# The last sequence's attention with two sets of score banks, exponentials and turned tiles in turn

**Profiler page.** The page is one execution under the profiler, slowest core; times in us unless marked ns, Lnnn a source line. Parts: engine busy times, 40 slices in busy tenths (PEclk is TensorE's granted clock), DMA queues, the critical chain, the costliest instruction groups (busy, mean ns, idle before and its releaser), DMA issues.

```text
span 2739.7 us, 54077 instructions
## 1 busy us (share of the span) xinstructions
PE 2575.7 (94%) x18304; PEld 2151.3 (79%) x18304; DVE 1642.4 (60%) x3945; ACT 1420.1 (52%) x3749; POOL 678.6 (25%) x1147
## 2 busy tenths in 40 slices
PE   5799999999999964999999999999999999999997
PEld 4566676676667642899999999999888888888885
DVE  6799999999999964634444443454443444444444
ACT  5688888888888862211112111123555555555554
POOL 1222222222222211323222222322221222222211
PEclk9899999999999977999999999999999999999998
DMA  4444444444444535311121211141111111111111
GB/s 151 94 95 100 93 98 97 100 92 96 99 93 96 93 63 144 105 69 69 54 84 54 77 56 74 61 150 66 47 54 38 54 54 46 46 46 54 46 38 39
DMA packets 335273, 211.06 MB, mean 77 GB/s; under 512 B 275568, under 2 KB 291952, under 8 KB 335216
## 3 DMA queue, kind: packets, MB, share of 16 engines
q1 hardware_dynamic: 335216, 210.34, 28.8%
HBM read 92.84 MB, written 50.33 MB: 52 GB/s over the span
## 4 chain that ended last, share of the span: by engine, by line
PE 56%; DVE 2%; issue 1%; ACT 1%; DMA 0%; POOL 0%; DVEq 0%; SPq 0%; POOLq 0%
PE AG L156 35%; PE Y L156 13%; PE XT L1314 3%; PE O L1337 2%; PE XT L1324 2%; PE XT L131 1%; DVE parts L1658 1%; DVE xhat L123 1%; PE Y L131 1%; PE O L1347 0%; DVE turned L185 0%; ACT stage L1554 0%; DMA stage<-in_ff_w_dram 0%; DVE mid_parts L1715 0%; POOL base L1870 0%
## 5 line engine op out<-in xcount | busy, mean ns | idle before, releaser
L156 PE MATMUL AG<-h_parts,up 128*128 128x256 f32 x6144 | 778.6, 284 | 13.4 <-DVE down L1639 10.1
L156 PEld LDWEIGHTS AG<-h_parts,up 128*128 128x128 f32 x6144 | 762.6, 192 | 26.0 <-issue 10.9
L599 ACT ACTIVATE e<-S,bias,qk_scale 128x256 f32<-128x256 f32 x1024 | 562.9, 569 | 113.5 <-POOL bias L805 113.5
L1522 ACT ACTIVATE gate<-AG,cols_pack 128x256 f32<-128x256 f32 x256 | 121.6, 475 | 668.8 <-PE AG L156 668.3
L1885 POOL TENSOR_TENSOR mid_parts<-mid_act,mid_parts 128x256 fp32r<-128x256 f32 x256 | 199.9, 781 | 1078.9 <-DVE mid_parts L1715 1078.9
L156 PE MATMUL Y<-down,mid_parts 128*128 128x512 f32 x1536 | 403.6, 399 | 0.0
L1708 DVE SCALAR_TENSOR_TENSOR mid_act<-AG,cols_pack,gate 128x256 f32<-128x256 f32 x256 | 123.4, 482 | 422.9 <-ACT gate L1522 421.9
L701 DVE TENSOR_REDUCE negmax<-S 128x4 f32<-128x1024 f32 x256 | 302.5, 1218 | 60.5 <-PE S L499 60.5
L156 PEld LDWEIGHTS Y<-down,mid_parts 128*128 128x128 f32 x1536 | 271.9, 189 | 68.7 <-issue 22.6
L719 DVE TENSOR_SCALAR pq<-e,rsum 128x256 uint16<-128x256 f32 x1024 | 292.1, 348 | 15.7 <-DMA pT<-pq 3.0
L147 PE MATMUL PJ<-w_a_wo,oT 128*128 128x512 f32 x512 | 239.4, 612 | 3.6 <-ACT oT L608 2.7
(11 more groups left out here) (125 smaller groups left out, 3411.4 us busy)
## 6 DMA issues: line engine op xcount, KB each, us to landing
stage<-in_ff_w_dram SPq DMA_DIRECT2D x48, 256.0 KB, 4.9
x_in<-in_x_dram SPq DMA_DIRECT2D x16, 512.0 KB, 3.9
ctx_in<-in_ctxT_dram SPq DMA_DIRECT2D x16, 512.0 KB, 3.6
mid_dram<-x SPq DMA_DIRECT2D x16, 512.0 KB, 2.7
own<-mid_dram SPq DMA_DIRECT2D x16, 512.0 KB, 3.3
own<-in_ctx_dram SPq DMA_DIRECT2D x16, 512.0 KB, 3.4
h_dram<-h3T SPq DMA_DIRECT2D x16, 512.0 KB, 2.6
k_dram<-own SPq DMA_DIRECT2D x16, 512.0 KB, 2.7
```

The lines of the kernel that those rows point to most:

```text
L156: last = nc.tensor.matmul(acc, lhs(l), rhs(r), start=(start and i == 0), stop=(stop and i == 2))
L599: nc.scalar.activation(e[:, g % E_BUFS, i, :], S[g % 2][:, i // 2, i % 2, :], ACT.Exp, bias=bias[:, g % 2, i:i + 1], scale=qk_scale[:, ph. ...
L1522: nc.scalar.activation(gate[:, f % 2, :], AG[f % 2][:, TOK:2 * TOK], ACT.Gelu, bias=ff_b1[:, c:c + 1]).then_inc(gate_done, 1)
```

**Starting point.**

| what | before |
|---|---|
| median of 3 runs | 2741.57 us (2741.06 to 2742.34) |
| the profiled execution's own time | 2741.51 us |
| its span | 2739.7 us |
| TensorE busy over the span | 94% |
| ScalarE busy over the span | 52% |
| VectorE busy over the span | 60% |
| last feed-forward sum (L1784) in the chain of waits, start | 2689.58 us |
| first scores of the last sequence (L1314), start | 2709.92 us |

**Computes.**

```python
q = (h @ Wq.T + bq).reshape(B, Qlen, H, dqk).transpose(0, 2, 1, 3)
...
scores = jnp.einsum('bhqd,bhkd->bhqk', q, k) / jnp.sqrt(jnp.float32(dqk))
probs = jax.nn.softmax(scores, axis=-1)
ctx = jnp.einsum('bhqk,bhkd->bhqd', probs, v)
ctx = ctx.transpose(0, 2, 1, 3).reshape(B, Qlen, H * dv)
return hidden_states + ctx
```

**Change tried.** The last sequence alone (s = B - 1) gets a second set of everything that a pair holds: score banks (AG), exponentials (in `h3T`), turned tiles (in `base`) and negated maxima. Pairs 0 and 2 use the first set, pairs 1 and 3 the second. The waits look one pair further back. The order on the engines changes too: TensorE makes the scores of pairs 0 and 1, turns both, then does product 0, scores 2, product 1, scores 3, turns pairs 2 and 3, and ends with their products. ScalarE makes the exponentials of two pairs and then copies the turned tiles of both. VectorE takes the maxima of pair 1 ahead of the result of the sequence before.

```diff
@@ -1135,7 +1135,7 @@
             turned4T = turned4[:].rearrange("p (k n) -> p k n", k=KC)
             parts4 = sb(both_halves, "parts4", [P, 2, KC, TOK], F32R)
             own = [sb(both_halves, f"own{i}", [P, 1024]) for i in range(4)]
-            negmax4 = sb(both_halves, "negmax4", [P, 2, TT])
+            negmax4 = sb(both_halves, "negmax4", [P, 2, 2, TT])
             sums4 = sb(both_halves, "sums4", [P, TT, H1])
             rsum4 = sb(both_halves, "rsum4", [P, TT, H1])
             AG = [ps(both_halves, f"AG{i}", [P, 512]) for i in range(2)]
@@ -1155,8 +1155,23 @@
                 W2 = ("Wq",) if attends else ("Wk", "Wv")
                 w2 = {n: w_late[i] for i, n in enumerate(W2)}
                 if attends:
-                    e4 = stage[:, 0, :].rearrange("p (s t n) -> p s t n", s=2, t=TT)
-                    p4T = stage[:, 1, :].rearrange("p (s t n) -> p s t n", s=2, t=TT)
+
+
+                    e4s = (stage[:, 0, :].rearrange("p (s t n) -> p s t n", s=2, t=TT),
+                           h3T[:].rearrange("p (s t) n -> p s t n", s=2))
+                    p4Ts = (stage[:, 1, :].rearrange("p (s t n) -> p s t n", s=2, t=TT),
+                            base[:].rearrange("p s (t n) -> p s t n", t=TT))
+                    X4s = (X4, [bank[:].rearrange("p (t n) -> p t n", t=TT) for bank in AG])
+
+                    def final(s):
+                        return isinstance(s, int) and s == B - 1
+
+                    def set_of(s, p):
+                        return p % 2 if final(s) else 0
+
+                    def pairs_ago(s, p):
+
+                        return max(p - 1, 0) if final(s) else p
                     res = stage[:, 2, :].rearrange("p (t d) -> p t d", t=TT)
                     x3_bv = own[0][:].rearrange("p (t d) -> p t d", t=TT)
                     oT4 = xhat2[:].rearrange("p t (q n) -> p (t q) n", n=TOK)
@@ -1307,11 +1322,11 @@
                         pe.wait_ge(k_moved, 16 * (s + 1))
                     if p or not first(s):
 
-                        pe.wait_ge(p4T_done, H1 * s + 2 * p)
+                        pe.wait_ge(p4T_done, H1 * s + 2 * pairs_ago(s, p))
                     for qt in range(TT):
                         for i in range(2):
                             r = DH1 * i
-                            ins = nc.tensor.matmul(X4[i][:, qt, :], q4T[r:r + DH1, p, qt * P:(qt + 1) * P],
+                            ins = nc.tensor.matmul(X4s[set_of(s, p)][i][:, qt, :], q4T[r:r + DH1, p, qt * P:(qt + 1) * P],
                                                    k4T[r:r + DH1, p, :], start=True, stop=True)
                             if qt == TT - 1:
                                 ins.then_inc(scores4_done, 1)
@@ -1321,8 +1336,8 @@
                         pe.wait_ge(exp4_done, TT * (H1 * s + h + 1))
                         for qt in range(TT):
                             for kc in range(TT):
-                                ins = nc.tensor.transpose(X4[h % 2][:, kc, qt * P:(qt + 1) * P],
-                                                          e4[:, h % 2, qt, kc * P:(kc + 1) * P], ident[:])
+                                ins = nc.tensor.transpose(X4s[set_of(s, p)][h % 2][:, kc, qt * P:(qt + 1) * P],
+                                                          e4s[set_of(s, p)][:, h % 2, qt, kc * P:(kc + 1) * P], ident[:])
                         ins.then_inc(probs4_transposed, 1)
 
                 def pe_pv4(pe, s, p):
@@ -1335,7 +1350,7 @@
                         for i in range(2):
                             h = 2 * p + i
                             ins = nc.tensor.matmul(O4[p // 2][i * DH1:(i + 1) * DH1, (p % 2) * TOK:(p % 2 + 1) * TOK],
-                                                   v4[:, kc, h * DH1:(h + 1) * DH1], p4T[:, i, kc, :],
+                                                   v4[:, kc, h * DH1:(h + 1) * DH1], p4Ts[set_of(s, p)][:, i, kc, :],
                                                    start=(kc == 0), stop=(kc == TT - 1))
                     ins.then_inc(pv4_done, 1)
 
@@ -1428,12 +1443,17 @@
                     pe_transpose4(pe, B - 2, 3)
                     pe_project(pe, B, "q", 1)
                     pe_pv4(pe, B - 2, 3)
-                    pe_scores4(pe, B - 1, 0)
+                    for p in range(2):
+                        pe_scores4(pe, B - 1, p)
                     pe_back4(pe, B - 2)
-                    for p in range(PAIRS):
+                    for p in range(2):
                         pe_transpose4(pe, B - 1, p)
-                        if p + 1 < PAIRS:
-                            pe_scores4(pe, B - 1, p + 1)
+                    for p in range(2):
+                        pe_pv4(pe, B - 1, p)
+                        pe_scores4(pe, B - 1, p + 2)
+                    for p in range(2, PAIRS):
+                        pe_transpose4(pe, B - 1, p)
+                    for p in range(2, PAIRS):
                         pe_pv4(pe, B - 1, p)
                     pe_back4(pe, B - 1)
 
@@ -1551,16 +1571,17 @@
 
                             act.wait_ge(rsum4_done, s)
                         for qt in range(TT):
-                            nc.scalar.activation(e4[:, h % 2, qt, :], X4[h % 2][:, qt, :], ACT.Exp,
-                                                 bias=negmax4[:, h % 2, qt:qt + 1],
+                            k = set_of(s, p)
+                            nc.scalar.activation(e4s[k][:, h % 2, qt, :], X4s[k][h % 2][:, qt, :], ACT.Exp,
+                                                 bias=negmax4[:, k, h % 2, qt:qt + 1],
                                                  accum_out=sums4[:, qt, h:h + 1]).then_inc(exp4_done, 1)
 
                 def act_p4T(act, s, p):
                     if p or not first(s):
-                        act.wait_ge(pv4_done, PAIRS * s + p)
+                        act.wait_ge(pv4_done, PAIRS * s + pairs_ago(s, p))
                     for h in (2 * p, 2 * p + 1):
                         act.wait_ge(probs4_transposed, H1 * s + h + 1)
-                        nc.scalar.copy(p4T[:, h % 2], X4[h % 2]).then_inc(p4T_done, 1)
+                        nc.scalar.copy(p4Ts[set_of(s, p)][:, h % 2], X4s[set_of(s, p)][h % 2]).then_inc(p4T_done, 1)
 
                 def act_oT4(act, s):
                     act.wait_ge(pv4_done, PAIRS * s + 2)
@@ -1625,9 +1646,11 @@
                     act_exp4(act, B - 2, 3)
                     act_p4T(act, B - 2, 3)
                     act_q(act, B)
-                    for p in range(PAIRS):
-                        act_exp4(act, B - 1, p)
-                        act_p4T(act, B - 1, p)
+                    for pair in (0, 2):
+                        for p in range(pair, pair + 2):
+                            act_exp4(act, B - 1, p)
+                        for p in range(pair, pair + 2):
+                            act_p4T(act, B - 1, p)
                     act_oT4(act, B - 1)
 
 
@@ -1741,7 +1764,8 @@
                 def dve_max4(dve, s, p):
                     for h in (2 * p, 2 * p + 1):
                         dve.wait_ge(scores4_done, H1 * s + h + 1)
-                        nc.vector.tensor_reduce(negmax4[:, h % 2, :], X4[h % 2], AX_X, ALU.max, negate=True).then_inc(
+                        nc.vector.tensor_reduce(negmax4[:, set_of(s, p), h % 2, :], X4s[set_of(s, p)][h % 2], AX_X, ALU.max,
+                                                negate=True).then_inc(
                             max4_done, 1)
 
                 def dve_rsum4(dve, s):
@@ -1851,9 +1875,10 @@
                     dve_rsum4(dve, B - 2)
                     dve_q(dve, B)
                     dve_oT4(dve, B - 2)
-                    dve_max4(dve, B - 1, 0)
+                    for p in range(2):
+                        dve_max4(dve, B - 1, p)
                     dve_result(dve, B - 2)
-                    for p in range(1, PAIRS):
+                    for p in range(2, PAIRS):
                         dve_max4(dve, B - 1, p)
                     dve_rsum4(dve, B - 1)
                     dve_oT4(dve, B - 1)
```

**After the run.** Run time stayed within half a per cent, down by 0.23%.

The kernel took 2736.87 us after the change (median of 20 runs) against 2742.35 us before (20 runs). The ratio is 0.9977 with a 95% interval of 0.997 to 0.9983, a gain of 0.23%, or 4.7 to 8.2 us. One execution after the change took 4672.95 us at a lower clock; it counts in the median (2736.81 us without it) and not in the ratio.

What follows compares the result with a forecast made beforehand. Bound by a chain once round per pair at the kernel's end; 12.1 us of ScalarE work less 0.4, plus 2.0 and 0.3 us idle, makes 14.0 us against 19.6, 5.6 us saved: 2736.0 us, range 2734.6 to 2738.2 us.

Steps and rivals of the forecast that it cites:

- ScalarE's own work: In the drain: four times 1.95 us of exponentials and four times 1.08 us of copies, 12.1 us, less 0.4 us.
- What bounds the drain: At the kernel's end, no engine full: a chain once round per pair, 19.6 us from first exponential to last product.
- ScalarE as the new limit: In the drain, pairs run two beside each other, so ScalarE limits; last product starts 14.0 us after the first exponential.
- 2.0 us of idle time in the middle: ScalarE before pair 2: product 1.11, scores 1.18, maximum 0.68 us, 3.0 us in all; pair 1's copies hide 1.0 us.
- For pair 3 it put 0.3 us: In the drain's second half: pair 3's scores, behind pair 1's product, add about 0.3 us.
- The clock: TensorE in the drain: full clock expected; gain about 4.3 us if middle is slow; 2742.9 us if low throughout.
- its 5.6 us: End of the kernel: the last product starts 5.6 us earlier after the first exponential; what follows stays as it is.
- the line of 0.2%: Whole kernel: a gain of 5.5 us, which the forecast sum barely passes.
- The total: Whole kernel: 2736.0 us predicted, with a range of 2734.6 to 2738.2 us.
- The forecast's chances: Whole kernel: faster by more than 0.2% 0.50, within 0.2% 0.47, slower by more 0.03.

**Why the prediction was right.**

The main cause of the measured gain: for the last sequence the pairs of heads go two at a time through scores, maximum, exponentials, turning and copies. Scores, maximum and turning of one pair run beside ScalarE's work for the other, and no longer behind it. The stretch from the first exponential to the last product fell from 19.58 us, with the whole chain of each pair on the path, to 13.67 us, of which ScalarE's own work is 11.4 us and its wait between the two halves 2.2 us; the whole drain, from the first scores of that sequence to the last addition of its result, from 26.60 to 20.69 us, by 5.91 us. The timed ratio of 0.9977 (0.997 to 0.9983) is a gain of 4.7 to 8.2 us.

The experiments split the 5.91 us. Filling TensorE's idle gaps in the kernel before, which only keeps the clock full, gave a drain of 25.96 us: 0.64 us less. The second set of banks and tiles in the old order of work, also at the full clock in that stretch, gave 23.73 us: another 2.23 us less, as the next scores no longer wait for the copies. The new order gave the last 3.04 us, down to 20.69 us, as scores, maximum and turning of every second pair leave the path. Neither the sets alone nor the clock explain the gain. The split rests on one profiled execution of each kernel; the timed ratios, 0.9998 (0.9988 to 1.0007) with the gaps filled and 0.9988 (0.9978 to 0.9998) with the second set alone, go the same way.

- What bounds the drain. The prediction said a chain of engines in turn that goes round once for each pair. Borne out: with the second set in the old order of work one link (the copy) went from the chain, and a round became 4.46 us instead of 5.21 us.
- ScalarE as the new limit, but not busy throughout. The prediction put 2.0 us of idle time in the middle, made of a product, scores and a maximum less the copies that hide some. Measured 1.99 us. For pair 3 it put 0.3 us; measured 0.25 us. With the scores of pairs 2 and 3 each put ahead of the product before them the idle time was 0.97 us and the drain 1.02 us shorter, which shows that a product in front of each pair's scores did stand on the path there.
- ScalarE's own work. Here the size was a little off: 12.1 us less 0.4 us of overlap, 11.7 us, were forecast. Measured were 11.4 us: 3.61 and 3.63 us of exponentials, 2.08 and 2.06 us of copies up to the last product. Each group of four exponentials ran 1.8 us to the next one's start, not 1.95 us, and copies of two pairs overlapped as well. That is the 0.3 us by which the drain gained more (5.9 us against 5.6 us).
- The clock. The prediction expected the full clock after the change, and the granted clock was 1.00 from 2712 to 2728 us. But it weighed the clock as something beside its 5.6 us, while its starting point, the 19.6 us from the first exponential to the last product before, already held pair 0's slow round (5.85 us against 5.21 us for the others). So part of the forecast gain was the clock's without being called so: at equal clock the change is worth 5.27 us in the drain (5.91 less 0.64 us), which lies under the line of 0.2% (5.5 us) that the prediction spoke of.
- The total. Forecast 2736.0 us, measured 2736.87 us. Most of the 0.87 us is the starting point: the forecast took 5.6 us off 2741.57 us, the median of three runs before, and 20 runs gave 2742.35 us. The medians differ by 5.48 us, which is closer to 5.6 us than the drain's 5.91 us is; with an interval of 4.7 to 8.2 us that closeness is luck. The profiled execution after lay 0.9 us above what the drain alone gives, since the work ahead of the drain ended later. The forecast's chances were near even between a gain over 0.2% and one within it; the measured 0.23% with an interval of 0.17% to 0.30% does not settle that line either.

The Trainium skill, "Perfetto Trace Analysis", section "Optimizing Tensor Performance", Matmuls, says that independent groups of matmuls should rotate through different PSUM banks, so that the emptying of one overlaps the next group. This case's traces agree: with the second set in the old order, where each pair's scores went into the banks that the copies did not hold, the drain was 2.23 us shorter at the same clock. The larger part, 3.04 us, came from the order in which all the engines take the pairs.

**What to carry to other kernels.**

Where a chain goes through several engines for one tile after another, a second set of buffers by itself takes away only the wait for the buffer (2.23 us here); the rest (3.04 us here) came when the order on every engine let the next pair's links run beside this one's. Then look for the engine that is now nearest to busy, and for what stands ahead of its next input: here it was a product in front of each pair's scores in TensorE's order, and with the scores first the drain was 1.02 us shorter. A second buffer is worth little where the wait for the first one falls into idle time: with one set of turned tiles the wait of 1.18 us cost 0.17 us in the first half, where ScalarE stood idle anyway, and 1.28 us in the second.

**What the runs showed of the hardware.**

In the kernel before, the clock of TensorE fell after work with gaps, none of which was long. In the 4.00 us up to 2715.1 us, shortly behind which it fell, TensorE had been busy 2.29 us, with no idle time over 0.8 us at a stretch. With seven turnings of the identity for each pair put into the gaps it had been busy 3.05 us in the same stretch, and the clock stayed at its upper level of 2.4 GHz. Without them, in the stretch from 2715.10 to 2718.80 us, it was granted 0.55 of that, nearly all at the lower level of 1.2 GHz, and pair 1's scores took 1.77 us instead of 1.13 us.

The same instructions met the clock otherwise from run to run. The last scores of the last sequence but one, which the change does not touch, took 2.08 us in the profiled execution before the change and 1.13 us in the one after it; the timeline of TensorE's work before:

```profile
2693.94 1.97 PE L131 MATMUL Y<-ident,xhat 128*128 128x128 f32 x8 [5.08 <-DVE xhat L123]
2695.70 1.91 PE L1324 MATMUL XT<-ident,stage 128*128 128x128 f32 x8
2698.29 2.08 PE L1314 MATMUL XT<-own 64*128 64x256 f32 x8 [0.68 <-ACT stage L1563]
2700.29 1.81 PE L1337 MATMUL O<-stage,own 128*64 128x256 f32 x8
```

and after:

```profile
2696.49 1.97 PE L131 MATMUL Y<-ident,xhat 128*128 128x128 f32 x8 [5.08 <-DVE xhat L123]
2698.25 1.91 PE L1339 MATMUL XT<-ident,stage 128*128 128x128 f32 x8
2700.84 1.13 PE L1329 MATMUL XT<-own 64*128 64x256 f32 x8 [0.68 <-ACT stage L1584]
2701.90 1.08 PE L1352 MATMUL O<-stage,own 128*64 128x256 f32 x8
```

Both had stood idle for 5.08 us and came back at the slow pace; the one after was at the full clock 4.35 us later (2700.84), while the one before was still slow at that distance (2698.29) and at the next product. The change as the cause is not borne out: three other kernels with its second set and the same order of instructions ahead of the drain, and the kernel before with the gaps filled, all had 2.08 us for these scores. Scores and product together differ by 1.68 us (0.95 and 0.73 us), which is, within 0.02 us, the 1.66 us by which the stretch ahead of the first scores differed: more than the 1.02 us that the place of the scores in the middle of the drain costs, and a reason to compare drains by their traces and at equal clocks. The Trainium skill, "TensorE: Matmul & The Clock Gate", section "Part 1: The HAM clock gate (the "warmup" mystery)", says of the warm-up that it varies from run to run, with other counts of slow matmuls in the same kernel. These two traces agree: behind the same idle time, one had 16 slow matmuls, and in the other the 8 of these scores and most of the product's were slow as well.
